# Attention as 256 interleaved slots of a head pair, transposes by DMA, expert layers in two phases

### Which function is being tuned?

```python
def attn(x, Wq, bq, Wk, bk, Wv, bv, Wproj, bproj, wq_feat, wk_feat):   # H=16, DH=64, F=256
    q = (x @ Wq + bq).reshape(b, n, H, DH)
    k = (x @ Wk + bk).reshape(b, n, H, DH)
    v = (x @ Wv + bv).reshape(b, n, H, DH)
    q_prime = exp(einsum('bnhd,df->bnhf', q, wq_feat))
    k_prime = exp(einsum('bnhd,df->bnhf', k, wk_feat))
    k_sum = k_prime.sum(axis=1)
    D_inv = 1.0 / (einsum('bnhf,bhf->bnh', q_prime, k_sum) + 1e-06)
    context = einsum('bnhf,bnhd->bhfd', k_prime, v)
    out = einsum('bnhf,bhfd,bnh->bnhd', q_prime, context, D_inv)
    return out.reshape(b, n, H * DH) @ Wproj + bproj

def ffn(x, Wr, br, W1, b1, W2, b2):          # 8 experts, 1024 -> 4096 -> 1024
    top1 = argmax(x.mean(axis=1) @ Wr + br)  # one expert for a whole batch element
    h = relu(x @ W1[top1] + b1[top1])
    return h @ W2[top1] + b2[top1]

x = x + attn(layernorm(x), ...)              # x: (8, 8192, 1024) float32
x = x + ffn(layernorm(x), ...)
```

### What does the change do?

The kernel is rewritten. Both attention stages work in groups of 512 tokens and in slots, one for a pair of heads and a group (128 slots for keys, 128 for queries). A slot of TensorE's program holds the features of one pair, the key or query matmuls of the pair eight slots ahead, the context (or numerator) matmuls of the pair before, and a value unit of the next group or a projection unit of the group 12 slots back. The normalized x, the attention output and the normalized x1 are transposed by DMA, always from SyncE's queue; the transposed x goes to memory (`xt_scr`) and is read back for the queries. Weights are laid out by the host so that each loads in long rows. In the context matmuls the exponentials are the stationary operand (65 columns move). Layer-norm statistics use `bn_stats`, and GpSimd adds the projection's bias to x. The selected weights load in eight blocks each (the first of W1 in four smaller ones); the first layer runs over all tokens (`TF` = 1024 at a time) and stores h in memory (`h_scr`), then the second reads it back.

```diff
+        def kunit(u):
...
+            for dc in range(8):
+                i_k = pe.matmul(dst[:, :], wt[:, c, dc, :], src[:, dc, :],
+                                start=(dc == 0), stop=(dc == 7))
+            i_k.then_inc(s_kmm, 1)
+        def kfeat(q):
+            t, p = q // 8, q % 8
+            pe.wait_ge(s_kev, q + 1)
+            for i in range(2):
+                if q >= 1:
+                    pe.wait_ge(s_exp, 2 * (q - 1) + i + 1)
+                for s in (2 * i, 2 * i + 1):
+                    for hh in range(2):
+                        o = hh * 512 + (s % 2) * 256
+                        i_f = pe.matmul(FP[i][:, o:o + 256],
+                                        kT[t % 2][64 * hh:64 * hh + 64, p, s * 128:(s + 1) * 128],
+                                        wkf[64 * hh:64 * hh + 64, :], start=True, stop=True)
+                i_f.then_inc(s_feat, 1)
+        def qfeat(q):
...
+            for fh in range(2):
+                pe.wait_ge(s_exp, 2 * (q - 1) + fh + 1)
+                for hh in range(2):
+                    i_f = pe.matmul(FP[fh][:, hh * 512:(hh + 1) * 512],
+                                    wqf[64 * hh:64 * hh + 64, fh * 128:(fh + 1) * 128],
+                                    kT[t % 2][64 * hh:64 * hh + 64, p, :], start=True, stop=True)
+        def nummm(q):
+            p = q % 8
+            pe.wait_ge(s_exp, 2 * q + 2)
+            pe.wait_ge(s_cev, q)
+            for s in range(4):
+                for hh in range(2):
+                    o = (s // 2) * 512 + ((s % 2) * 2 + hh) * 65
+                    for fh in range(2):
+                        a = fh * 1024 + hh * 512 + s * 128
+                        b = ((2 * p + hh) * 2 + fh) * 65
+                        i_c = pe.matmul(NN[:, o:o + 65], kp[q % 3][:, a:a + 128], ctxT[:, b:b + 65],
+                                        start=(s % 2 == 0 and hh == 0 and fh == 0), stop=(fh == 1),
+                                        skip_group_check=True)
+            i_c.then_inc(s_cmm, 1)
+        for q in range(QS):
+            kfeat(q)
+            kunit(q + 8)
+            if q >= 1:
+                ctxmm(q - 1)
+            if q + 8 < QS:
+                vunit(q + 8, (q % 8) // 2, q % 2)
+        for q in range(QS, NSL + LAG):
+            if q < NSL:
+                qfeat(q)
+            if q + 8 < NSL:
+                kunit(q + 8)
+            if q == QS:
+                ctxmm(q - 1)
+            elif q <= NSL:
+                nummm(q - 1)
+            if q - QS - LAG >= 0:
+                proj(q - QS - LAG)
...
+        def att(t):
+            sp.wait_ge(s_cev, QS + 8 * (t + 1))
+            if t >= 2:
+                sp.wait_ge(s_pmm, 8 * (t - 1))
+            for s in range(4):
+                sp.dma_start_transpose(out=attT[t % 2][:, :, s * 128:(s + 1) * 128],
+                                       in_=atok[t % 2][:, s, :]
+                                       ).then_inc(s_att[4 * (t % 2) + s], 16)
...
+        def exps(q):
+            for i in range(2):
+                act.wait_ge(s_feat, 2 * q + i + 1)
+                if i == 0 and q >= 3:
+                    act.wait_ge(s_cmm, q - 2)
+                act.activation(kp[q % 3][:, i * 1024:(i + 1) * 1024], FP[i][:, :], AF.Exp
+                               ).then_inc(s_exp, 1)
...
+        for t in range(NT1):
+            pe.wait_ge(s_yld[t % 2], 16 * (t // 2 + 1))
+            for fc in range(32):
+                n = 32 * t + fc
+                if t == 0 and (fc < 4 or fc % 4 == 0):
+                    pe.wait_ge(s_w1[fc if fc < 4 else 3 + fc // 4], 16)
+                if n >= 2:
+                    pe.wait_ge(s_relu, n - 1)
+                for hf in range(2):
+                    for dc in range(8):
+                        i_f = pe.matmul(FP[n % 2][:, hf * 512:(hf + 1) * 512], w1[:, fc, dc, :],
+                                        yT[t % 2][:, dc, hf * TG:(hf + 1) * TG],
+                                        start=(dc == 0), stop=(dc == 7))
+                i_f.then_inc(s_f1, 1)
+        pe.wait_ge(s_relu, 32 * NT1)
+        for j in range(NT2):
+            pe.wait_ge(s_hld[j % 2], 16 * (j // 2 + 1))
+            for s in range(4):
+                m = 4 * j + s
+                for hf in range(2):
+                    if m >= 2:
+                        pe.wait_ge(s_oc, 2 * (m - 2) + hf + 1)
+                    bk = FP[hf][:, (m % 2) * 512:(m % 2 + 1) * 512]
+                    for fc in range(32):
+                        if j == 0 and s == 0 and hf == 0 and fc % 4 == 0:
+                            pe.wait_ge(s_w2[fc // 4], 16)
+                        i_o = pe.matmul(bk, hb[j % 2][:, fc, s * 128:(s + 1) * 128],
+                                        w2[fc // 8][:, fc % 8, hf * 512:(hf + 1) * 512],
+                                        start=(fc == 0), stop=(fc == 31))
+                    i_o.then_inc(s_f2, 1)
```

More of the change, by code:

```diff
@@ L20 @@
 H = 16
-FD = 256
 DFF = 4096
 NEXP = 8
[L24 to L29, removed]
+TG = 512
+NG = SEQ // TG
+NS = 8
+TF = 1024
+NT1 = SEQ // TF
+NT2 = SEQ // TG
+LAG = 12
 def build_program():
     nc = bass.Bass("TRN2", target_bir_lowering=False)
[L35 to L55, removed]
@@ new lines, in ext @@
+    def ext(name, shape, dt=F32):
+        return nc.dram_tensor(name, shape, dt, kind="ExternalInput")
+    x_d = ext("x", [SEQ, D])
+    wq_d = ext("wq", [128, 8, 1024])
+    wk_d = ext("wk", [128, 8, 1024])
+    wv_d = ext("wv", [128, 2, 4096])
+    wp_d = ext("wp", [128, 8192])
+    bq_d = ext("bq", [128, 8])
+    bk_d = ext("bk", [128, 8])
+    bv_d = ext("bvrep", [128, D])
+    bp_d = ext("bprep", [128, D])
+    wqf_d = ext("wqf", [128, 256])
+    wkf_d = ext("wkf", [128, 256])
+    wr_d = ext("wrl", [128, 64])
@@ L92, in build_program @@
[L92 to L106, removed]
@@ new lines, in build_program, with const @@
+    x1t = ([at(f"x1t{i}", [128, D], F32, 156 * KB + 4096 * i) for i in range(4)]
+           + [at(f"x1t{i + 4}", [128, D], F32, 104 * KB + 4096 * i) for i in range(4)])
+    co = [192768]
+    def const(name, shape, dt):
+        n = 1
+        for v in shape[1:]:
+            n *= v
+        n *= 2 if dt == BF16 else 4
+        t = at(name, shape, dt, co[0])
+        co[0] += (n + 31) // 32 * 32
+        return t
+    bvrep = const("bvrep_s", [128, D], F32)
+    bprep = const("bprep_s", [128, D], F32)
@@ new lines, in build_program @@
+    b2rep = at("b2rep", [128, D], F32, 192768)
+    wqf = const("wqf_s", [128, 256], BF16)
+    wkf = const("wkf_s", [128, 256], BF16)
+    bqc = const("bqc", [128, 8], F32)
+    bkc = const("bkc", [128, 8], F32)
+    wr = const("wr_s", [128, 8, 8], F32)
+    brr = const("brr", [128, 8], F32)
+    cst = const("cst_s", [128, 16], F32)
+    onesf = const("onesf", [128, 128], F32)
+    epsc = const("epsc", [128, 1], F32)
+    st6 = const("st6", [128, 4, 12], F32)
+    mv = [const(f"mv{i}", [128, 4, 2], F32) for i in range(2)]
@@ new lines, in build_program @@
+    lnv = [const(f"lnv{i}", [128, 4], F32) for i in range(2)]
+    rstd = [const(f"rstd{i}", [128, 4], F32) for i in range(2)]
+    nmr = const("nmr", [128, 4], F32)
+    den = const("den", [128, 8], F32)
+    rec = const("rec", [128, 8], F32)
+    ysp = const("ysp", [128, 8, 64], F32)
+    ysum = const("ysum", [128, 8], F32)
+    rprod = const("rprod", [128, 8, 8], F32)
+    rsum = const("rsum", [128, 8], F32)
+    rsc = const("rsc", [128, 8], F32)
+    rmx = const("rmx", [128, 2], F32)
+    rcd = const("rcd", [128, 8], F32)
@@ L156, in build_program, with ps @@
+    idx = const("idx", [128, 4], I32)
+    b1s = const("b1s", [128, 32], F32)
+    def ps(name, n):
+        return ctx.enter_context(nc.psum_tensor(name, [128, n], F32))
+    FP = [ps("fa", 1024), ps("fb", 1024)]
+    KQ = ps("kq", 512)
+    VP = ps("vp", 512)
+    NN = ps("nn", 1024)
+    s_c0 = sem("s_c0")
+    s_c1 = sem("s_c1")
+    s_wk = [sem(f"s_wk{i}") for i in range(8)]
+    s_wv = [sem(f"s_wv{i}") for i in range(2)]
     s_wq = sem("s_wq")
     s_wp = sem("s_wp")
-    s_ms = sem("s_memset")
@@ L159, in build_program @@
[L159 to L162, removed]
+    s_ms = sem("s_ms")
+    s_d = sem("s_d")
+    s_x = [sem(f"s_xload{i}") for i in range(8)]
+    s_st = sem("s_st")
     s_ln = sem("s_ln")
     s_rstd = sem("s_rstd")
-    s_aff = sem("s_aff")
-    s_tp = sem("s_tp")
-    s_tpev = sem("s_tpev")
+    s_xn = sem("s_xn")
+    s_xT = [sem(f"s_xT{i}") for i in range(3)]
+    s_xst = [sem(f"s_xst{i}") for i in range(3)]
@@ L168, in build_program @@
+    s_xld = [sem(f"s_xld{i}") for i in range(2)]
     s_kmm = sem("s_kmm")
@@ new lines, in build_program @@
+    s_yT = [sem(f"s_yTl{i}") for i in range(8)]
+    s_yred = sem("s_yred")
+    s_ysst = [sem(f"s_ysst{i}") for i in range(2)]
+    s_rv = sem("s_rv")
+    s_rpe = sem("s_rpe")
+    s_idx = sem("s_idx")
+    s_b1 = sem("s_b1")
+    s_b2 = sem("s_b2")
+    s_w1 = [sem(f"s_w1_{i}") for i in range(11)]
+    s_w2 = [sem(f"s_w2_{i}") for i in range(8)]
```

(187 more changed lines are left out.)

1189 lines of the change are left out of this document (412 added, 777 removed).

### What did one profiled run look like?

One profiled execution on the slowest core, in us unless ns is written; L12 is line 12 of the kernel. 1 busy time (PEld: TensorE's weight loads), 2 busy tenths in 40 slices (PEclk: granted clock), 3 DMA queues, 4 the chain that ended last, 5 costly groups with the idle time before them and its releaser, 6 DMA issues.

```text
span 5168.4 us, 64943 instructions; the slowest of 8 cores (5159.5 to 5168.4 us)
## 1 busy us (share of the span) xinstructions
PE 4053.8 (78%) x24823; PEld 2259.4 (44%) x24999; DVE 1345.6 (26%) x2666; ACT 1291.5 (25%) x2339; POOL 45.6 (1%) x57
## 2 busy tenths in 40 slices
PE   4887788786666666666666662799999999999999
PEld 2333333333333333333333331455666555665555
DVE  3333323333444444444444432000000000000000
ACT  1233223222222222222222220222222222222222
POOL 0000000000000000000000003000000000000000
PEclk8877877786766766666666765899999999999999
DMA  4110111012011111111111105511111111111110
GB/s 104 33 33 17 33 33 33 17 33 33 31 48 41 41 42 61 41 41 41 61 42 41 42 33 107 94 42 41 58 42 43 44 42 41 58 42 46 42 41 33
DMA packets 123101, 231.51 MB, mean 45 GB/s; under 512 B 6554, under 2 KB 72490, under 8 KB 121780
## 3 DMA queue, kind: packets, MB, share of 16 engines
q1 hardware_dynamic: 61812, 118.12, 7.6%
q10 hardware_dynamic: 50688, 83.89, 4.3%
q0 software_dynamic: 10304, 25.33, 3.2%
HBM read 168.74 MB, written 83.89 MB: 49 GB/s over the span
## 4 chain that ended last, share of the span: by engine, by line
PE 74%; DVE 14%; issue 6%; ACT 3%; DMA 1%; ACTq 1%; another core or an unknown queue 0%; DVEq 0%; POOL 0%; SPq 0%; POOLq 0%
PE px L863 16%; PE pk L878 9%; PE pv L878 9%; PE px L747 6%; PE px L665 5%; PE pv L679 4%; PE pk L827 3%; DVE lnsum L381 3%; PE ps L765 2%; PE px L765 2%; PE pv L827 2%; PE pv L796 2%; PE ps L712 2%; DVE selw L383 2%; PE pc L712 2%
## 5 line engine op out<-in xcount | busy, mean ns | idle before, releaser
L863 PE MATMUL px<-a,selw 128*128 128x256 bf16 x8192 | 909.9, 272 | 83.9 <-DMA selw<-w,idx_s 56.6
L358 ACT ACTIVATE a<-px,b1selT 128x256 bf16<-128x256 f32 x1024 | 481.2, 473 | 1473.1 <-PE px L863 1472.2
L863 PEld LDWEIGHTS px<-a,selw 128*128 128x128 bf16 x8192 | 733.9, 97 | 258.2 <-issue 100.6
L878 PE MATMUL pv<-selw,a 128*128 128x512 bf16 x1984 | 446.0, 380 | 59.6 <-ACT a L358 32.4
L878 PE MATMUL pk<-selw,a 128*128 128x512 bf16 x2016 | 451.4, 379 | 1.7
L635 DVE SCALAR_TENSOR_TENSOR d<-pv,warena 128x512 f32<-128x512 f32 x64 | 41.2, 686 | 1480.4 <-PE pv L881 1480.4
L878 PEld LDWEIGHTS pv<-selw,a 128*128 128x128 bf16 x2048 | 195.9, 98 | 294.5 <-issue 69.0
L747 PE MATMUL px<-a,warena 128*128 128x256 bf16 x2048 | 291.5, 315 | 30.3 <-DVE a L418 30.3
L878 PEld LDWEIGHTS pk<-selw,a 128*128 128x128 bf16 x2048 | 194.9, 98 | 241.2 <-issue 14.5
L679 PE MATMUL pv<-warena,a 128*128 128x512 bf16 x1007 | 230.4, 379 | 75.0 <-DVE a L443 74.1
L765 PE MATMUL ps<-a,wqf_s 64*128 64x256 bf16 x512 | 152.8, 400 | 164.9 <-DVE selw L517 158.6
(11 more groups left out here) (138 smaller groups left out, 3585.3 us busy)
## 6 DMA issues: line engine op xcount, KB each, us to landing
selw<-x SPq DMA_DIRECT2D x16, 2048.0 KB, 9.6
selw<-x SPq DMA_DIRECT2D x32, 1024.0 KB, 7.7
x1scr<-selw ACTq DMA_DIRECT2D x32, 1024.0 KB, 8.4
warena<-x1scr SPq DMA_DIRECT2D x32, 1024.0 KB, 8.2
out<-d ACTq DMA_DIRECT2D x32, 1024.0 KB, 8.8
ytscr<-d ACTq DMA_DIRECT2D x32, 512.0 KB, 5.7
a<-ytscr SPq DMA_DIRECT2D x32, 512.0 KB, 4.1
warena<-wk POOLq DMA_DIRECT2D x1, 2048.0 KB, 30.9
```

What stands on the lines that cost most here:

```text
L358: act.activation(h_C[:, fc, :], PX[:, (fc % 2) * 512:(fc % 2) * 512 + 256], AF.Relu, bias=b1selT[:, fc:fc + 1], scale=1.0).then_inc(s_hev, 1)
L863: i_f = pe.matmul(PX[:, (fc % 2) * 512:(fc % 2) * 512 + 256], w1v[:, dc, fc * 128:(fc + 1) * 128], yv[:, dc, :], start=(dc == 0), stop=(dc ...
L878: pe.matmul(pb, h_C[:, fc, st * 128:(st + 1) * 128], w2v[:, fc, half * 512:(half + 1) * 512], start=(fc == 0), stop=False)
```

### How fast was the old version?

| what | value |
|---|---|
| time, median of 3 runs | 5169.25 us (5168.92 to 5363.66) |
| span of the profiled execution, slowest core | 5168.4 us (cores 5159.5 to 5168.4) |
| TensorE matmul busy | 4053.8 us (78%) |
| TensorE weight load busy (overlaps matmuls) | 2259.4 us (44%) |
| VectorE busy | 1345.6 us (26%) |
| ScalarE busy | 1291.5 us (25%) |
| granted TensorE clock, mean over the span | 0.816 of full speed on that core |
| chain that ended last | TensorE 74%, VectorE 14%, issue 6%, ScalarE 3% |
| memory traffic | 168.74 MB read, 83.89 MB written |

### Faster or slower?

Faster: a run takes 34.6% less time than it did.

The kernel after takes 3384.3 us (median of 4 runs, 3374.1 to 3636.5); its time is 0.654 of that of the kernel before (95% interval 0.6522 to 0.6558), some 1,785 us less.

A forecast was written before the change was run, and what follows sets the result against it. The prediction took a badly fed TensorE at a low clock to bound the attention; 256 slots of 6.0 us (1,536), experts 1,830 and start, drained slots, routing and first weights 140 sum to about 3,510 us, range 3,370 to 3,800.

The forecast's parts named there:

- gaps and clock bounded the attention: Attention before: TensorE sets the pace but is badly fed, busy 524 of 650 and 1,158 of 1,740 us, clock 0.78 and 0.68.
- start, drained slots, routing and first weights: Parts outside the full slots and the expert products: together estimated at 140 us.
- A slot of 6.0 us: Attention, each of 256 slots: matmuls of 3.5, 0.9 and 1.6 us, 1,536 us in all against about 3,140 before.
- Sixteen products of 65 columns: Attention slot: 0.135 us each at the low clock, estimated at 0.1, or 1.6 us a slot.
- Features: Attention slot: feature matmuls of 2,048 columns at 0.111 us per 256, 0.9 us a slot.
- The full clock throughout: Whole kernel after: TensorE expected at the full clock, where the attention stages before had 0.78 and 0.68.
- The expert stage at 1,830 us: Expert layers: 8,192 matmuls of 512 columns at 0.22 us, 1,803 us, with edges 1,830; before 994 + 958 us.
- Storing the activations: Expert layers: storing and reloading the activations is hidden, as DMA was 0.13 busy there.
- The row named for 0.22: Profile row cited for the price of a 512-column matmul: 451.4 / 2,016, taken as 0.22 us.
- The strongest way to slower: Query slots: eight DMA transposes per group on one queue, at 20 us each, giving 5,300 us; chance of slower 0.02.
- The rival with a clock near 0.75: Attention slots: if the clock stayed near 0.75, slots of about 7.7 us and some 3,950 us; no chance of its own.

### Why was the prediction right, and where its terms were off?

**The cause.** The kernel became 1,785 us faster mainly because TensorE in the attention no longer waits in line for other engines: ahead of the expert layers its idle time fell from 1,020 to 328 us, and its mean granted clock there rose from 0.71 to 0.92. Runs on both kernels show what the waits cost, with TensorE's work kept. Taking the one-slot lag between features and the products behind them out of the new kernel cost 799 us (4,173 us); the waits for the division alone grew by 342 us there. Undoing the interleaving within a group cost 223 us (3,597 us), net of a wait for reloaded x of 144 us that is gone there. In the old kernel, moving layer-norm statistics of the key stage behind the context additions alone gave 213 us (4,955 us), and reordering the query stage as well another 240 us (4,715 us). Putting back about as many columns as the rewrite took from TensorE cost 196 us (3,570 us), so these columns alone are not the cause. How the gain splits is an estimate from windows weighted by granted clock: 692 us idle time, 547 us clock (some 200 in the key stage and 320 in the query stage), 447 us work, and 109 us in the expert stage. That the clock comes back with the waits is shown in the old key stage, where 213 us came from waits of 86.5 us, and in the new query stage, where removing the wait for the reloaded x took it from 0.90 to 0.99. In the old query stage it is not shown: there the reordering gave the waits' own length, and the clock stayed low.

**The forecast of 3,510 us held (3,384 us measured, within 3,370 to 3,800), by terms that missed both ways.** That gaps and clock bounded the attention was right, and so were the size and direction. That the sum came so near is partly luck: the slots took 358 us less than forecast, a wait that it left out took 144 us, and start, drained slots, routing and first weights 86 us more.

- *A slot of 6.0 us* was 1.4 us too long: 4.6 us measured in both stages, 358 us over 256 slots. Sixteen products of 65 columns were put at 1.6 us and take 0.52: the price was scaled from products measured at the low clock, between waits. Features were put at 0.9 us, as if their columns ran one after another, and take 0.54 us for 2,048 columns. Eight products of 512 columns take 1.73 us from start to start in the same trace, so 2,048 columns in a row would take some 0.86 us, an estimate; the products of a pair's two heads, each on 64 of the 128 rows, overlap. The Trainium skill says so in "TensorE: Matmul & The Clock Gate", Part 3 (packing small matmuls): products in different row groups run concurrently. The trace agrees, with its 0.54 us.
- *The full clock throughout* held in the key stage (0.98) and not in the query stage (0.90). What lowered it there was a wait that the forecast left out: TensorE stood 143.9 us for the transposed x to be read back, up to 12.7 us a group. The load itself takes 6.5 us, but GpSimd's program reaches it only after stores of the attention stage's result (x1) and additions of 2.4 us. Issued early from ScalarE's queue instead, the same load brought the kernel to 3,235 us and the clock in that stage to 0.99.
- *140 us for start, drained slots, routing and first weights* was too little: 1,548 us to the first expert product, less 256 x 4.6 and the 143.9, leave 226 us. The slower products behind those waits and 29 us of waits for the division are in it too. The first product starts at 64.4 us: it waits for the first four transposes by DMA, which take 40.9 us while the weights load.
- *The expert stage at 1,830 us* took 1,825 us, with two misses that cancel. Storing the activations was not hidden at first: ScalarE waited 52.2 us for the store buffers while the selected weights were still loading, and TensorE 43.3 us for ScalarE. The products took 0.216 us (eight in 1.73 us), not 0.22, some 33 us less in all. The row named for 0.22 gives 0.224 by its 2,016 records; 0.22 comes out with the 2,048 products that the program issues.
- *The strongest way to slower*, eight transposes by DMA per group at 20 us each, was not there: in the median they land after 2.8 us (attention output) and 4.6 us (x and the result). The rival with a clock near 0.75 was not there either (0.98 and 0.90); the nearest to it is the run without the lag, with 0.82 in its query stage.

**What stays open.** Reordering the old kernel's query stage took 251 us out of two waits of TensorE (for the exponentials at the start of a group's heads, and for VectorE's copy of the column sums) and gave 262 us on the cores compared, so the clock gave next to nothing back there (0.68 to 0.72). Gaps alone do not keep it low: in that run a group's heads ran at 0.50 for 13.0 us of which TensorE was busy 12.6, and in the old key stage with the statistics moved a group ran 18.5 us at 0.50 without a break. What keeps the clock low in such stretches was not found, and it was not tried whether the new kernel's full clock comes from the 512-column products that stand between the heads in each slot. From the reordered old kernel (4,715 us) to the new one 1,331 us remain. The runs price three parts of the new kernel, the lag, the interleaving within a group and the columns (799, 223 and 196 us), each taken out alone, so they need not add up. Transposes by DMA in place of TensorE, features side by side, and query groups of 512 tokens in place of 256 were not tried alone; in the old query stage TensorE waited 92 us for copies of its own transposes (34.9 + 28.7 + 28.3).

### What carries over to other kernels?

Read TensorE's granted clock by stage beside its busy time: the old query stage, busy 67% of the time at a clock of 0.68, used by this estimate less than half of what the full clock allows. Give each engine's program work of another group to do while a result crosses to the next engine, one slot ahead for exponentials and a dozen behind for the projection, and check that loads for the next group do not stand behind stores and additions of the last one in a queue that runs in program order. A price taken from products between waits and at the low clock is no price for the dense stage.

### What did the runs show of the hardware?

- The clock of TensorE does not go by its idle share alone. With a gap of 2.13 us in every slot of 6.77 us it stayed at 0.99. After gaps of 5.93 and 12.69 us eight products of 512 columns took 3.60 and 3.21 us, not 1.89, and after one of 6.82 us four of 256 columns took 1.03 us, not 0.61. The low level can outlast the gap: over the 27 us behind those 6.82 us it was 0.50, with TensorE busy 25.5 of them, and it was 1.00 again only within the 512-column products that followed. In another group it was 0.50 for 18.5 us in which TensorE never paused, with no wait over 1.54 us in the 39 us before. The Trainium skill, "TensorE: Matmul & The Clock Gate", Part 1, has the low clock as the default that activity lifts, with levels of 1.2 and 2.4 GHz. These rows fit the two levels; that activity alone lifts the clock they do not bear out, with 18.5 busy us at the low one.
- Sixteen pairs of a 128x128 weight load and a product of 65 columns follow one another in 0.48 to 0.52 us, 30 to 32 ns a pair, although each load is recorded with 98 ns: by these records loads overlap the products and each other.
- Transposes by DMA of 128 x 1024 values land 2.8 to 4.6 us after their issue in the running stages (medians), and took about 10 us each (40.9 us for four) while the weights were loading, at a DMA share of 0.96 over the first 40 us.
